# Attention scores in quarters of the array: one head per 32 rows, two accumulated passes, three layout transfers per window

### What is the reference?

```python
# _lepe_attn: 2 branches, 4 heads of 16 channels, windows of 512 tokens (128 x 4 or 4 x 128)
lepe = conv3x3_depthwise(vwin) + cbias
attn = softmax(einsum('whnd,whmd->whnm', qw * d ** -0.5, kw), axis=-1)
o = einsum('whnm,whmd->whnd', attn, vw) + lepe
```

### What does the change do?

A head now owns 32 rows of the array: 16 channels of the high and 16 of the low part, or twice the high part. A score tile is made by two accumulated matmuls, the first with the high query part twice against both key parts, the second with the low query part twice. The row maxima's scores are made likewise; the matmul that subtracts the maxima stays single. The order within a block of 128 keys is rewritten so that four matmuls in a row use four different row groups. Transfers per window fall from sixteen to three (each writes 128 rows). ScalarE's copy of the finished output moves between the second and third exponential of a slot's first block. The convolution alternates among three temporary buffers in place of two, with its waits moved.

```diff
-CAT_DMAS = 4 * NH // 2
+CAT_DMAS = 3
+QUAD = P // NH
+def max_block(t, g):
+    return (t.R, KC - 1) if g == 0 else (t.M, g - 1)
+MAX_HEADS = (2, 3, 0, 1)
...
 # SyncE
-                    for j in range(NH):
-                        if t.P:
-                            for side, cat in ((0, qcat), (1, kcat)):
-                                for half in range(2):
...
-                                    at = HALF * (j % 2) + 2 * D * half
-                                    sp.dma_start(cat[at:at + 2 * D, t.P.q, j // 2, :], rows) \
-                                        .then_inc(s_cat[j // 2][t.P.q], DMA)
+                        q = parts[0:HB, t.P.q % 2, :, :]
+                        for part in range(2):
+                            twice = bass.AP(tensor=q.tensor, offset=q.offset + WT * part,
+                                            ap=[[q.ap[0][0], HB], [0, 2], [1, WT]])
+                            sp.dma_start(qcat[:, t.P.q, part, :], twice).then_inc(s_cat[t.P.q], DMA)
+                        k = parts[HB:P, t.P.q % 2, :, :]
+                        both = bass.AP(tensor=k.tensor, offset=k.offset, ap=[[k.ap[0][0], HB], [WT, 2], [1, WT]])
+                        sp.dma_start(kcat[:, t.P.q, :], both).then_inc(s_cat[t.P.q], DMA)
...
 # TensorE: a block of 128 keys
+                    def score(j, part):
+                        n = a_no["scores", t.nT, NH * g + j]
+                        rows = slice(QUAD * j, QUAD * j + QUAD)
+                        if part == 0:
+                            pe.wait_ge(s_ae, a_free(n))
+                        pe.matmul(a_bank(n), kcat[rows, t.T.q, P * g:P * g + P], qcat[rows, t.T.q, part, :],
+                                  start=(part == 0), stop=False, tile_position=(QUAD * j, 0), skip_group_check=True)
...
+                    def score_for_max(j, part):
+                        n = v_no["max", win.g, NH * block + j]
...
+                        if part == 0:
+                            pe.wait_ge(s_ve, v_free(n))
...
+                    def first_part():
...
+                        for part in range(2):
+                            for j in (0, 1):
+                                if t.T:
+                                    score(j, part)
+                            for j in (2, 3):
+                                if win:
+                                    score_for_max(j, part)
+                        if t.T:
+                            for j in (0, 1):
+                                less_max(j)
+                            for j in (2, 3):
+                                score(j, 0)
+                    def second_part():
+                        if t.T:
+                            for j in (2, 3):
+                                score(j, 1)
+                        if win:
+                            for j in (0, 1):
+                                score_for_max(j, 0)
+                        if t.T:
+                            for j in (2, 3):
+                                less_max(j)
+                        if win:
+                            for j in (0, 1):
+                                score_for_max(j, 1)
...
                 def slot(t):
                     for g in range(KC):
-                        step(t, 2 * g)
+                        first_part, second_part = scores(t, g)
+                        first_part()
                         if g == 0 and t.F:
                             values(t.F, t.nF, KC - 1)
                         if g > 0 and t.T:
                             values(t.T, t.nT, g - 1)
-                        step(t, 2 * g + 1)
+                        second_part()
...
 # ScalarE
                         if t.T:
-                            for u in range(NH * g, NH * g + NH):
+                            for u in range(NH * g, NH * g + NH // 2):
                                 exponentials(t, u)
                         if g == 0 and t.F:
                             store_out(t)
+                        if t.T:
+                            for u in range(NH * g + NH // 2, NH * g + NH):
+                                exponentials(t, u)
...
 # GpSimd: convolve
-                        if n > 2:
-                            pool.wait_ge(s_cvc, base + 2 * n - 2)
-                            settle(pool)
                         src, cut, wgt = tap(n)
-                        pool.tensor_scalar(tmp[n % 2][cut], src, wgt, 0.0,
+                        pool.tensor_scalar(tmp[n % 3][cut], src, wgt, 0.0,
                                            ALU.mult, ALU.add).then_inc(s_cvc, 1)
                         if n > 1:
-                            if n == 2:
-                                pool.wait_ge(s_cvc, base + 2 * n - 2)
+                            pool.wait_ge(s_cvc, base + 2 * n - 2)
                             cut = tap(n - 1)[1]
-                            pool.tensor_tensor(acc[cut], acc[cut], tmp[(n - 1) % 2][cut], ALU.add).then_inc(s_cvc, 1)
-                            settle(pool)
+                            pool.tensor_tensor(acc[cut], acc[cut], tmp[(n - 1) % 3][cut], ALU.add).then_inc(s_cvc, 1)
```

More of the change, by code:

```diff
@@ L31 @@
 VQ = 3
-HALF = 64
+QUAD = P // NH
 PROBS = 12
 A_BANKS, V_BANKS = 4, 3
-LAG = 2
 MAXUNIT = 1024.0
@@ L119, in pipeline @@
         body(Slot(b, 0, s, False))
-def max_unit(t, k):
-    return (t.R, 2 * KC + k - LAG) if k < LAG else (t.M, k - LAG)
+def max_block(t, g):
+    return (t.R, KC - 1) if g == 0 else (t.M, g - 1)
+MAX_HEADS = (2, 3, 0, 1)
 def bank_order():
@@ L134, in bank_order @@
             for g in range(KC):
[L135 to L143, removed]
+                win, block = max_block(t, g)
+                for j in range(NH):
+                    if t.T:
+                        a["scores", t.nT, NH * g + j] = na
+                        na += 1
+                for j in MAX_HEADS:
+                    if win:
+                        v["max", win.g, NH * block + j] = nv
+                        nv += 1
                 if g == 0 and t.P:
@@ L190, in build @@
         cv_acc = sb("cv_acc", [P, 256])
-        cv_tmp = [sb(f"cv_tmp{i}", [P, 256]) for i in range(2)]
+        cv_tmp = [sb(f"cv_tmp{i}", [P, 256]) for i in range(3)]
         cv_out = sb("cv_out", [P, VQ, 256])
@@ L203, in build @@
         cols = sb("cols", [P, 10 + NF])
-        mx = sb("mx", [P, 2, 2, 2, U // 2])
-        mxh = sb("mxh", [P, 2, U // 2], FP16)
+        mx = sb("mx", [P, 2, 2, U])
+        mxh = sb("mxh", [P, U], FP16)
         mxb = sb("mxb", [2 * U, P], FP16)
@@ L218, in build @@
         workb = work[:, :].bitcast(FP16)
[L219 to L222, removed]
+        qcat = workb[:, 0:4096].rearrange("p (q s n) -> p q s n", q=CATQ, s=2)
+        kcat = workb[:, 4096:6144].rearrange("p (q n) -> p q n", q=CATQ)
+        qmax = workb[:, 6144:7168].rearrange("p (q n) -> p q n", q=2)
+        units = workb[:, 7168:7296]
         probs = work[:, 6144:12288].rearrange("p (u n) -> p u n", u=PROBS)
@@ L273, in build @@
         a_st = [sem(f"a_written{i}") for i in range(A_N)]
-        s_cat = [[sem(f"cat_heads{2 * h}_{i}") for i in range(CATQ)] for h in range(2)]
+        s_cat = [sem(f"cat{i}") for i in range(CATQ)]
         s_mrow = sem("max_rows_filled")
@@ L279, in build @@
         d_st = [sem(f"d_written{i}") for i in range(2)]
-        SP_OWNS = {DMA: a_st + s_cat[0] + s_cat[1] + [s_mrow] + c_st + d_st}
+        SP_OWNS = {DMA: a_st + s_cat + [s_mrow] + c_st + d_st}
         s_af, s_vf = sem("a_banks_filled"), sem("v_banks_filled")
@@ L476, in slot @@
                         settle(sp)
-                    for j in range(NH):
-                        if t.P:
-                            for side, cat in ((0, qcat), (1, kcat)):
-                                for half in range(2):
-                                    s = parts[HB * side + D * j:HB * side + D * j + D, t.P.q % 2, :, :]
-                                    rows = bass.AP(tensor=s.tensor, offset=s.offset + (0 if side else WT * half),
-                                                   ap=[[s.ap[0][0], D], [WT if side else 0, 2], [1, WT]])
-                                    at = HALF * (j % 2) + 2 * D * half
-                                    sp.dma_start(cat[at:at + 2 * D, t.P.q, j // 2, :], rows) \
-                                        .then_inc(s_cat[j // 2][t.P.q], DMA)
[L488 to L497, removed]
@@ new lines, in slot @@
+                        sp.dma_start(kcat[:, t.P.q, :], both).then_inc(s_cat[t.P.q], DMA)
+                    if t.R:
+                        if t.R.w == 0 and t.R.branch == 0:
+                            sp.wait_ge(s_kset, 2 * (b + 1))
+                        sp.wait_ge(s_ae, a_emptied(a_no["max_rows", t.nR]))
+                        if t.nR >= 2:
+                            sp.wait_ge(s_af, filled(a_no["scores", t.nR - 2, U - 1]))
+                        settle(sp)
+                        for low in range(2):
```

(69 more changed lines are left out.)

### What does the profiler show before the change?

One profiled execution on the slowest core, in us unless ns is written; L12 is line 12 of the kernel. 1 busy time (PEld: TensorE's weight loads), 2 busy tenths in 40 slices (PEclk: granted clock), 3 DMA queues, 4 the chain that ended last, 5 costly groups with the idle time before them and its releaser, 6 DMA issues. The chain is left out here.

```text
span 5857.4 us, 112536 instructions
## 1 busy us (share of the span) xinstructions
PE 5433.4 (93%) x31662; PEld 1941.6 (33%) x31662; DVE 4546.2 (78%) x11509; ACT 3744.8 (64%) x8085; POOL 3680.4 (63%) x6550
## 2 busy tenths in 40 slices
PE   5999998978999998969999989879999989789898
PEld 3222222443222223442222224332222234344443
DVE  6999996557999994559999975579999955477776
ACT  5777885336777883357778863267778843355555
POOL 5888884136888882148888851268888831366666
PEclk6999999987999999969999999979999999899889
DMA  3222221122222221122222211222222211111111
GB/s 73 42 42 42 43 42 41 49 60 44 43 42 43 42 43 43 42 67 43 43 43 42 42 42 43 52 56 43 42 42 42 43 41 48 37 47 47 40 39 33
DMA packets 330230, 262.75 MB, mean 45 GB/s; under 512 B 89744, under 2 KB 288208, under 8 KB 329680
## 3 DMA queue, kind: packets, MB, share of 16 engines
q1 hardware_dynamic: 329680, 256.35, 19.1%
HBM read 69.39 MB, written 50.33 MB: 20 GB/s over the span
## 5 line engine op out<-in xcount | busy, mean ns | idle before, releaser
L1105 DVE TENSOR_REDUCE mx<-ps 128x1 f32<-128x512 f32 x4096 | 2601.5, 685 | 256.4 <-PE ps L643 246.3
L910 ACT ACTIVATE work<-ps 128x512 f32<-128x512 f32 x4096 | 2232.6, 601 | 674.1 <-PE ps L635 654.7
L643 PE MATMUL ps<-work 64*128 64x512 f16 x4096 | 1576.9, 389 | 38.0 <-DMA work<-parts 30.6
L629 PE MATMUL ps<-work 64*128 64x512 f16 x4096 | 1234.2, 382 | 5.4 <-issue 4.4
L635 PE MATMUL ps<-work 64*128 64x512 f16 x4096 | 1216.7, 378 | 0.0
L1405 POOL TENSOR_TENSOR cv_acc<-cv_acc,cv_tmp 128x192 f32<-128x192 f32 (+1 forms) x1792 | 1127.8, 629 | 0.0
L1399 POOL TENSOR_SCALAR cv_tmp<-vT,cw 128x192 f32<-128x192 f32 (+1 forms) x2048 | 899.7, 442 | 319.9 <-POOL cv_acc L1405 319.9
L672 PE MATMUL ps<-work,vaug 128*20 128x512 f32 x8192 | 1080.6, 599 | 18.8 <-ACT o_sb L922 10.5
L973 ACT ACTIVATE work<-ps,cols 128x512 f32<-128x512 f32 x512 | 352.5, 688 | 757.9 <-PE ps L762 754.3
L1314 POOL TENSOR_TENSOR lnr<-mv,konst 128x4 f32<-128x4 f32 (+1 forms) x224 | 45.9, 205 | 1049.5 <-DVE mv L1055 1049.5
L629 PEld LDWEIGHTS ps<-work 64*128 64x128 f16 x4096 | 234.4, 94 | 1179.4 <-ACT work L910 867.2
(11 more groups left out here) (131 smaller groups left out, 7123.3 us busy)
## 6 DMA issues: line engine op xcount, KB each, us to landing
work<-parts SPq DMA_DIRECT2D x4096, 32.0 KB, 2.0
work<-in_x SPq DMA_DIRECT2D x128, 128.0 KB, 2.8
xn_scratch<-work SPq DMA_DIRECT2D x128, 128.0 KB, 2.4
imgT<-xn_scratch SPq DMA_DIRECT2D x128, 128.0 KB, 2.8
imgT<-in_x SPq DMA_DIRECT2D x128, 128.0 KB, 2.7
x_scratch<-imgT SPq DMA_DIRECT2D x128, 128.0 KB, 2.3
att<-x_scratch SPq DMA_DIRECT2D x32, 512.0 KB, 4.3
out<-work SPq DMA_DIRECT2D x32, 512.0 KB, 3.4
```

Of the source, the lines that this page charges most:

```text
L629: pe.matmul(a_bank(n), kcat[rows, t.T.q, h, P * i:P * i + P], qcat[rows, t.T.q, h, :], start=True, stop=False, tile_position=(HALF * odd, ...
L643: pe.matmul(v_bank(n), qcat[rows, win.q, mh, P * mi:P * mi + P], kcat[rows, win.q, mh, :], start=True, stop=True, tile_position=(HALF * od ...
L910: act.activation(probs[:, (U * t.nT + u) % PROBS, :], a_bank(n), ACT.Exp).then_inc(s_ae, 1)
L1105: dve.tensor_reduce(mx[:, win.q % 2, odd, 0, unit:unit + 1], v_bank(n), AX.X, ALU.max, negate=True) \
```

### How fast was the old version?

| What | Value |
|---|---|
| median of three runs | 5864.52 us (5852.7 to 5874.89) |
| profiled execution, its own time | 5859.41 us |
| its span in the profile | 5857.4 us |
| TensorE busy | 5433.4 us, 93% |
| VectorE busy | 4546.2 us, 78% |
| ScalarE busy | 3744.8 us, 64% |
| GpSimd busy | 3680.4 us, 63% |
| mean granted TensorE clock | 0.943 |

### What was predicted before the run?

The prediction took TensorE to bound the attention stage: 0.88 us saved per window, 225 us over 256 windows, half of it (about 112 us) kept after bank hand-overs, giving 5752 us, range 5650 to 5900.

### Faster or slower?

Slower: a run takes 8.0% more time than it did.

The changed kernel takes 6324.38 us (median of four runs, 6320.67 to 6329.38) against 5860.6 us for the kernel before on the same chip: a ratio of 1.0796, 95% interval 1.0774 to 1.0818. It is 464 us slower. The forecast was 5752 us.

A forecast was written before the change was run, and what follows sets the result against it.

The forecast's parts named there:

- four quarters run side by side: Attention stage, TensorE: four 32-row matmuls run together as two do now; a block loses one group, 0.22 us.
- a saving of 225 us: TensorE in the attention stage: five groups of four replace six pairs per block, 0.88 us per window, 225 us in all.
- the size of the bank hand-overs: PSUM banks in the attention stage: waits lose part of the 225 us; half, about 112 us, taken as kept.
- the maxima come in twos from three banks: VectorE's row maxima: it gets them in twos from three banks, among the bank hand-overs; no size of its own.
- its exponentials: ScalarE at a block's end: two exponentials at 0.60 us must empty the score banks of heads 2 and 3.
- the next bound: VectorE in the attention stage: 12.11 us of work per window, so TensorE can give at most 238 us.
- The named way to slower: TensorE's quarters run only two at a time: ten pairs replace six, adding 900 us, 6765 us; slower given 0.22.
- transfers and convolution are off the path: Fewer, larger transfers and the third convolution buffer touch SyncE and GpSimd, idle enough not to set the end.

### Why was the prediction wrong?

**The main cause.** The change is 464 us slower because TensorE's new order takes PSUM banks before VectorE and ScalarE have emptied them. It waits 2.80 us per window for that in the second half of an image and about 2.5 us in the first, against 0.88 us that the denser array saves. Per window: 13.04 - 0.88 + 2.80 = 14.96 us, where the trace shows 14.99 after 13.04 in the kernel before. The order alone, put into the old kernel with its old array layout and full work, took it from 5863 to 6262 us.

**Right: four quarters run side by side.** The prediction counted six pairs of matmuls per block before and five groups of four after, at the same 0.22 us, and a saving of 225 us. Groups of four do start 0.22 us apart. With the maxima, the exponentials and the copies of queries, keys and values cut to 64 columns, so that banks come free early, the changed kernel took 5687 us, against 5838 us for the old kernel with its maxima and exponentials cut: 151 us less. A window was 12.49 us with 0.29 us of waiting still in it, so that about 12.2 us is TensorE's own, as 13.04 - 0.88 = 12.16 has it. The Trainium skill, page "TensorE: Matmul & The Clock Gate", section "The mechanism", says that TensorE pulls a weight load ahead of running matmuls where it goes to other row groups, or to the background weight buffer. The trace agrees that loads and matmuls overlap: the loads of a second group of four begin at 700.04 us, beside the matmuls of the first group, which run from 700.03 to 700.42 in the same four row groups. By which of the two ways the trace does not show.

**The failed step: the size of the bank hand-overs.** The prediction saw that PSUM banks would be handed over later, and took half of the 225 us for it, 0.44 us per window, by no sum. TensorE's waits for banks were 2.80 us per window. That the maxima come in twos from three banks was said there, but not priced; the copies that share the scores' banks were not counted. A block's matmuls come in two parts, three groups of four ahead of the value products and two behind them; the waits lie in the first part, which takes 0.75 us where nothing holds it.

First, the maxima. The old order took a bank for one tile of scores for the maxima at a time, spread over the block and filled by one pass. The new one takes two at once at the start of a block, directly behind two that were completed at the end of the block before; each now needs two passes. VectorE needs 1.29 us for the two, and TensorE has only small products of 0.59 us between in two blocks of a window. There are three such banks, used in turn (a ring), and the transposed output passes through the same ring, so that the second new tile needs the bank of the very last one. This held the first parts of two blocks at 1.67 us instead of 0.75 us. With the maxima cut to 64 columns the changed kernel fell from 6324 to 6023 us, the largest effect of one cut alone.

Second, ScalarE. The prediction named its exponentials; cutting them to 64 columns alone gave only 57 us. In the two other blocks of a window, which lose 0.31 and 0.65 us, what TensorE waited for was a copy: the projected queries and keys, the values and the maxima's rows take banks of the same ring as the scores. The order before took the banks of heads 2 and 3 after the 0.99 us of value products, the new one ahead of them, and there the copies, one ending at 711.21 us for a matmul at 711.27, were not done. With maxima and exponentials cut the window still held 0.94 us of such waits; cutting the copies of queries, keys and values too took the time from 5815 to 5687 us.

**Right, but of no use: the next bound.** The prediction read VectorE's 12.11 us of work per window as the next limit. It was not reached: VectorE's busy time fell from 186 to 161 of 200 us. The limit was the path from a tile's completion through its reduction to the next use of its bank, and a busy share does not show the length of a path. The Trainium skill, page "TensorEngine Tiling (Array Packing)", section "PSUM Bottleneck", warns that after a fourfold packing the emptying of PSUM may become the bottleneck. The trace agrees as to the place, but here the emptying engine idled: 0.68 us before the very reduction that TensorE then waited for.

**The named way to slower did not happen.** It had quarter rows running only two at a time, ten pairs in a block, for 6765 us. Groups of four that begin 0.22 us apart rule it out, so the strongest cause that the prediction gave for a slower kernel is not the one that made it slower.

**Right: transfers and convolution are off the path.** In the two windows looked at (700 to 730 us), no wait of TensorE ended on a transfer or on GpSimd, and the waits on VectorE and ScalarE make up the whole loss. The convolution buffer, the transfers and ScalarE's moved copy were not undone one by one.

**What stays open.** The order alone cost 399 us with half rows and one pass: 1.79 us of waits per window, 0.94 us of them on ScalarE's copies and 0.85 us on VectorE's maxima. In the changed kernel the two blocks held by copies lose 0.96 us, about the same, and the two held by the maxima 1.84 us. So what the packing adds to the waiting, 0.99 us per window, lies in the maxima's banks. How much of it is due to the second pass, which holds a maximum's bank for another 0.22 us, and how much to having one group less to cover the waits, was not separated. No run had the packed layout in an order that spreads the claims, so whether the 225 us can be had with the full work is not shown.

### What carries over to other kernels?

When matmuls are regrouped to fill the array, write down for each PSUM bank when it is completed, how long its reader takes, and how much TensorE work lies between that and the next claim on it; a saving of 0.88 us per window is lost as soon as one ring comes up short by more. Banks that are claimed in bursts, or ahead of a long product that used to cover their emptying, cost more than banks claimed one at a time, even where every reader has idle time left. And a ring shared by scores and small copies waits for what stands ahead in the reader's queue, however short the copy: that of the maxima's rows took 0.27 us, but ended 1.76 us after ScalarE had begun the two exponentials and two copies ahead of it.

### What was not expected of the hardware?

With no bank to wait for, twelve matmuls over 32 rows and 512 columns begin in three groups 0.22 us apart, each with its own weight load: twelve loads and twelve matmuls in a first part of 0.75 us. Loads were not in the way, though five groups of four need 20 of them per block where six pairs needed 12.

Cutting both readers, maxima and exponentials, to an eighth of their columns moved the old kernel by only 22 us (5861 to 5838), though VectorE had been busy for 186 of 200 us and was then for 80: in that order TensorE set the time.
